# GAT sums on one core: one key one-hot in four on ScalarE, a longer gather ring laid over x, and the row split on VectorE

**Profiler page.** How to read it: one execution, slowest core, us unless ns; L and a number is a source line. 1 busy time by engine, 2 the same in 40 slices (tenths; PEclk the granted TensorE clock), 3 DMA queues, 4 the chain that set the end, 5 groups by cost and what they waited for, 6 DMA issues and landing times. The chain is left out here.

```text
span 2468.9 us, 50956 instructions
## 1 busy us (share of the span) xinstructions
PE 1790.2 (73%) x18592; PEld 1305.5 (53%) x18592; DVE 1705.2 (69%) x5447; ACT 526.4 (21%) x920; POOL 925.6 (37%) x859
## 2 busy tenths in 40 slices
PE   3777689588748429563899875739998665699886
PEld 1333444243324228562777755627776555477765
DVE  7999711511251564688999848889998478899874
ACT  6444300211130100101333220013332200233221
POOL 2000000000010000571877727727777276477760
PEclk9999999798869855555999975569999755699987
DMA  1333300000000022683444418924443287244430
GB/s 73 112 112 115 125 1 1 0 1 0 1 0 0 7 98 69 194 273 101 114 117 115 116 50 219 287 65 116 116 116 103 72 250 233 72 120 116 112 84 27
DMA packets 130428, 241.03 MB, mean 98 GB/s; under 512 B 35487, under 2 KB 47950, under 8 KB 129358
## 3 DMA queue, kind: packets, MB, share of 16 engines
q1 hardware_dynamic: 85758, 173.53, 22.6%
q0 software_dynamic: 25440, 45.06, 7.6%
q10 hardware_dynamic: 19056, 20.23, 2.8%
HBM read 201.91 MB, written 36.82 MB: 97 GB/s over the span
## 5 line engine op out<-in xcount | busy, mean ns | idle before, releaser
L1335 POOL DMA_INDIRECT sum_ring<-h_tab,gather_row x720 | 783.5, 1088 | 373.8 <-issue 237.0
L1740 PE MATMUL psum<-sum_key_hot,sum_lo_coef 128*128 128x200 bf16 x3456 | 398.0, 265 | 63.2 <-issue 40.2
L1703 PE MATMUL psum<-sum_table,nodes 128*81 128x240 f32 x1800 | 424.3, 370 | 0.0
L1740 PEld LDWEIGHTS psum<-sum_key_hot,sum_lo_coef 128*128 128x128 f16 x3456 | 333.1, 116 | 123.0 <-DVE sum_key_hot L1476 55.7
L1633 ACT ACTIVATE sum_table<-psum 128x500 f32<-128x500 f32 x432 | 253.6, 587 | 604.1 <-PE psum L1740 598.4
L1476 DVE TENSOR_SCALAR sum_key_hot<-iota_key,scan_b 128x200 bf16<-128x200 bf16 x1728 | 362.9, 279 | 27.5 <-PE psum L1740 26.1
L1659 PE MATMUL psum<-as_parts,sum_table 128*128 128x25 bf16 x7344 | 231.5, 183 | 153.1 <-DVE sum_table L1379 152.4
L1466 DVE TENSOR_TENSOR sum_lo_coef<-sum_lo_hot,coef 128x512 f16<-128x512 f16 x864 | 322.3, 412 | 0.1
L1659 PEld LDWEIGHTS psum<-as_parts,sum_table 128*128 128x128 bf16 x7344 | 211.9, 104 | 173.0 <-issue 172.9
L1703 PEld LDWEIGHTS psum<-sum_table,nodes 128*81 128x81 f32 x1800 | 253.9, 153 | 60.4
L475 PE MATMUL psum<-adj,parts 128*128 128x512 bf16 (+1 forms) x1225 | 249.8, 360 | 0.0
(11 more groups left out here) (325 smaller groups left out, 1745.0 us busy)
## 6 DMA issues: line engine op xcount, KB each, us to landing
sum_table<-e_lo SPq DMA_DIRECT2D x204, 384.0 KB
sum_lo_hot<-d_lo SPq DMA_DIRECT2D x216, 256.0 KB
d_lo<-adj_lo_hot SPq DMA_DIRECT2D x102, 256.0 KB
sum_ring<-h_tab,gather_row POOLq DMA_INDIRECT x720
attr<-in_attr ACTq DMA_DIRECT2D x6, 1088.0 KB
h_tab<-sum_table ACTq DMA_DIRECT2D x3, 1525.0 KB
xT<-in_xT ACTq DMA_DIRECT2D x1, 1562.5 KB, 7.6
temp<-in_x SPq DMA_DIRECT2D x6, 256.0 KB, 5.6
```

Of the source, the lines that this page charges most:

```text
L1335: nc.gpsimd.indirect_dma_start(out=ring[:, p % SLOTS, k, :], out_offset=None, in_=h_tab, in_offset=bass.IndirectOffsetOnAxis(ap=at, axis=0 ...
L1703: last = nc.tensor.matmul(psum[0:WIDE + 1, OUT_BANK + b % 2, 0:BATCH * REG], lhsT=nodes[:, h, 0:WIDE + 1], rhs=table[:, b % 2, h].rearrang ...
L1740: last = nc.tensor.matmul(to[:, :, at:at + WIN], lhsT=lo_coef[:, c % COEF_RING, part, :, k], rhs=key_hot[:, c % SUM_KEY_RING, k].rearrange ...
```

**Starting point.**

| what | before |
|---|---|
| median of 3 runs | 2471.67 us (2469.52 to 2472.34) |
| profiled execution | 2470.59 us, span 2468.9 us |
| PE busy | 1790.2 us (73%) |
| DVE busy | 1705.2 us (69%) |
| ACT busy | 526.4 us (21%) |
| POOL busy | 925.6 us (37%) |
| key one-hots (L1476, DVE) | 1728 instructions, 362.9 us |
| ring gathers (L1335, POOL) | 720 instructions, 783.5 us |
| copies to the table (L1633, ACT) | 432 instructions, 253.6 us |

**Reference program.**

```python
def _gat_conv(h_in, src, dst, eattr, W, a_src, a_dst, We, a_e, b, n_nodes):
    h = h_in @ W
    alpha_src = h @ a_src
    alpha_dst = h @ a_dst
    alpha_e = eattr @ We @ a_e
    alpha = alpha_src[src] + alpha_dst[dst] + alpha_e
    alpha = jax.nn.leaky_relu(alpha, NEG_SLOPE)
    m = jax.ops.segment_max(alpha, dst, num_segments=n_nodes)
    ea = jnp.exp(alpha - m[dst])
    denom = jax.ops.segment_sum(ea, dst, num_segments=n_nodes)
    coef = ea / denom[dst]
    out = jax.ops.segment_sum(h[src] * coef[:, None], dst, num_segments=n_nodes)
    return out + b
...
skip = x
h = _gat_conv(x, src, dst, eattr, W1, as1, ad1, We1, ae1, b1, n)
h = jax.nn.relu(h)
h = _gat_conv(h, src, dst, eattr, W2, as2, ad2, We2, ae2, b2, n)
h = jax.nn.relu(h)
h = _gat_conv(h, src, dst, eattr, W3, as3, ad3, We3, ae3, b3, n)
return h + skip
...
x = _layernorm(x + _L3_gnn_ref(x, edge_index, edge_attr_16, ...), axis=-1)
```

**Change tried.** Three things change in each GAT layer. The fourth key one-hot of every tabled quad is made by ScalarE, as the positive part of 1 - (key - iota)^2 in two activations; VectorE makes the other three. The gather ring has nine places in place of six; the three new ones lie over x, which is stored to DRAM before and loaded again, into the space of another tensor, in the last layer. The two subtractions that split the node rows go from GpSimd to VectorE, around the first one-hot of the picks, and GpSimd waits for its scatters after the gathers, not before them.

```diff
@@ -53,7 +53,8 @@
 SUPERS = QUADS // SUPER
 TABLED = SUPERS * RUN * RUNS_IN_SUPER
 PAIRS = SUPERS * (RUNS_IN_SUPER - 1)
-SLOTS = 6
+SLOTS = 9
+OWN_SLOTS = 6
 ROW = 3 * (WIDE + 1) + 1
 PAIR_BANK = 6
 BATCH = 12
@@ -169,6 +170,7 @@
     e_coef = dram("e_coef", [EP])
     e_lo = dram("e_lo", [EP], BF16)
     h_tab = dram("h_tab", [NP, ROW], BF16)
+    d_xT = dram("d_xT", [P, NP])
 
 
     xT = sb("xT", [P, NP])
@@ -894,6 +896,10 @@
     nodes = sb("nodes", [P, NT, WIDE + 1])
     gather_row = sb("gather_row", [P, SUPERS, RUNS_IN_SUPER - 1, 4 * GATHERED], I32)
     iota_place = sb("iota_place", [P, WIN])
+    hi_flat = sb("hi_hot", [P, CH * NT], U8)
+    hi_hot = hi_flat[:].rearrange("p (c h) -> p c h", h=NT)
+    x_last = hi_flat[:].bitcast(F32)[:, 0:NP]
+    x_kept, x_back = sem("x_kept", True), sem("x_back", True)
     weights = {k: sb("sb_" + k, list(t[k].shape)) for k in t
                if k.startswith(GAT_WEIGHTS) and not k.startswith("b_gat") and k != "w_gat2"}
     coef = sb("coef", [P, 2, CH], F16)
@@ -919,10 +925,12 @@
             wxx_zeroed = sem("wxx_zeroed")
             bias_landed = sem("bias_landed")
             lo_ready = sem("lo_ready")
+            iota_made = sem("iota_made")
             lo_stored = sem("lo_stored")
 
             @block.sync
             def _(sp):
+                sp.dma_start(d_xT, xT[:]).then_inc(x_kept, 16)
                 for dst, src in ((hi_k[:], d_hi), (passes_i[:], d_passes), (src_sl[:], t["src_sl"]),
                                  (src_cl[:], t["src_cl"])):
                     sp.dma_start(dst, src).then_inc(loaded, 16)
@@ -944,7 +952,7 @@
                 nc.gpsimd.iota(iota_row[:], [[1, P]], base=0, channel_multiplier=0,
                                allow_small_or_imprecise_dtypes=True)
                 nc.gpsimd.iota(iota_key[:], [[1, KEYS]], base=0, channel_multiplier=0,
-                               allow_small_or_imprecise_dtypes=True)
+                               allow_small_or_imprecise_dtypes=True).then_inc(iota_made, 1)
                 nc.gpsimd.iota(iota_place[:], [[1, WIN]], base=-WIN, channel_multiplier=0,
                                allow_small_or_imprecise_dtypes=True)
 
@@ -1021,7 +1029,6 @@
     pen_last = gb("pen_last", [P, CH], BF16)
     not_loop = gb("not_loop", [P, CH], BF16)
     loop_share = gb("loop_share", [P, CH])
-    hi_hot = gb("hi_hot", [P, CH, NT], U8)
     link_rows = gb("link_rows", [1, 4, P])
     crow = gb("crow", [1, P + 2])
     col = gb("col", [P, 1])
@@ -1238,6 +1245,7 @@
             sem(f"gat{l}_{k}") for k in ("leading_made", "rest_made", "middle_made", "parts_split", "rows_stored",
                                          "coef_copied"))
         gathered = [sem(f"sum{l}_gathered{k}") for k in range(SLOTS)]
+        off_made, last_key_made = sem(f"sum{l}_off_made"), sem(f"sum{l}_last_key_made")
         picks_made, pair_built = sem(f"sum{l}_picks_made"), sem(f"sum{l}_pair_built")
         landed = sem(f"sum{l}_landed")
         lo_landed = [sem(f"sum{l}_lo_landed{k}") for k in range(LO_GROUPS)]
@@ -1255,12 +1263,19 @@
             row_f = kb("sum_row_f", [1, QUADS])
             row_tabled = kb("sum_row_tabled", [1, TABLED], I32)
             row_pair = kb("sum_row_pair", [1, GATHERED * PAIRS], I32)
-            ring = kb("sum_ring", [P, SLOTS, 4 * GATHERED, ROW], BF16)
+            own_ring = kb("sum_ring", [P, OWN_SLOTS, 4 * GATHERED, ROW], BF16)
+            x_ring = xT[:].bitcast(BF16)[:, 0:(SLOTS - OWN_SLOTS) * 4 * GATHERED * ROW].rearrange(
+                "p (s c e) -> p s c e", c=4 * GATHERED, e=ROW)
+
+            def ring(slot):
+                return own_ring[:, slot] if slot < OWN_SLOTS else x_ring[:, slot - OWN_SLOTS]
+
             pick_hot = kb("sum_pick_hot", [P, 2, 4 * GATHERED, WIN], BF16)
             pick_coef = kb("sum_pick_coef", [P, 2, 2, 4 * GATHERED, WIN], F16)
             lo_hot = kb("sum_lo_hot", [P, LO_GROUPS, 2, P, 4], F16)
             lo_coef = kb("sum_lo_coef", [P, COEF_RING, 2, P, 4], F16)
             key_hot = kb("sum_key_hot", [P, SUM_KEY_RING, 4, KEYS], BF16)
+            key_off = kb("sum_key_off", [P, 2, KEYS], BF16)
             table = kb("sum_table", [P, 2, NT, BATCH, REG])
 
             flat = table[:].rearrange("p a h j w -> p (a h j w)")
@@ -1286,6 +1301,9 @@
                         sp.wait_ge(lo_used, i * 4 + (k + 1))
                         sp.dma_start(lo_rep[:, k, :], e_lo[bass.ds(i * (4 * HALF * P) + k * HALF * P, HALF * P)]
                                      .partition_broadcast(P)).then_inc(pick_landed[k], 16)
+                if l == len(LAYERS) - 1:
+                    sp.wait_ge(as_moved, 1)
+                    sp.dma_start(x_last, d_xT).then_inc(x_back, 16)
                 passes = sp.value_load(passes_i[0:1, 0:1], min_val=1, max_val=passes_most)
                 with sp.Fori(0, passes) as s:
                     for g in range(TABLED // 2):
@@ -1294,7 +1312,7 @@
                         sp.dma_start(lo_hot[:, g % LO_GROUPS].rearrange("p a j k -> p (a j k)"),
                                      d_lo[tabled_quad(2 * g) // 2]).then_inc(lo_landed[g % LO_GROUPS], 16)
                     sp.wait_ge(pass_done, 4)
-                    for made, most in ((key_made, 4 * TABLED), (parts_made, 2 * TABLED), (built, TABLED),
+                    for made, most in ((key_made, 3 * TABLED), (off_made, TABLED), (last_key_made, TABLED), (parts_made, 2 * TABLED), (built, TABLED),
                                        (copied, TABLED), (contracted, BATCHES), (added, ADDS), (prepared, 14),
                                        (picks_made, 2 * PAIRS), (pair_built, PAIRS)):
                         sp.wait_ge(made, most)
@@ -1310,12 +1328,7 @@
 
             @block.gpsimd
             def _(pool):
-                nc.gpsimd.memset(row_parts[:, :, ROW - 1:ROW], 0.0)
-                pool.wait_ge(leading_made, 1)
-                nc.gpsimd.tensor_tensor(row_rest, nodes[:], part_of_row(0), ALU.subtract).then_inc(rest_made, 1)
-                pool.wait_ge(middle_made, 1)
-                nc.gpsimd.tensor_tensor(part_of_row(2), row_rest, part_of_row(1), ALU.subtract
-                                        ).then_inc(parts_split, 1)
+                nc.gpsimd.memset(row_parts[:, :, ROW - 1:ROW], 0.0).then_inc(parts_split, 1)
                 pool.wait_ge(asad_made, 1)
                 for k in range(NT):
                     nc.gpsimd.indirect_dma_start(
@@ -1323,7 +1336,7 @@
                         in_=asad[:, k, 1:2], in_offset=None).then_inc(scattered, 16)
                 pool.wait_ge(rows_made, 1)
                 nc.gpsimd.memset(acc[0:WIDE + 1, 0, :], 0.0).then_inc(acc_zeroed, 1)
-                pool.wait_ge(scattered, 16 * NT)
+                pool.wait_ge(x_kept, 16)
                 pool.wait_ge(rows_stored, 16)
                 passes = pool.value_load(passes_i[0:1, 0:1], min_val=1, max_val=passes_most)
                 with pool.Fori(0, passes) as s:
@@ -1333,11 +1346,12 @@
                         for k in range(4 * GATHERED):
                             at = gather_row[:, p // (RUNS_IN_SUPER - 1), p % (RUNS_IN_SUPER - 1), k:k + 1]
                             nc.gpsimd.indirect_dma_start(
-                                out=ring[:, p % SLOTS, k, :], out_offset=None, in_=h_tab,
+                                out=ring(p % SLOTS)[:, k, :], out_offset=None, in_=h_tab,
                                 in_offset=bass.IndirectOffsetOnAxis(ap=at, axis=0)
                                 ).then_inc(gathered[p % SLOTS], 16)
                     for k in range(SLOTS):
                         pool.wait_ge(gathered[k], 16 * 4 * GATHERED * len(range(k, PAIRS, SLOTS)))
+                    pool.wait_ge(scattered, 16 * NT)
                     nc.gpsimd.dma_reset()
                     pool.sem_inc(pass_done, 1)
                     pool.wait_ge(next_pass, s + 1)
@@ -1390,9 +1404,13 @@
                     nc.vector.tensor_reduce(as_cl[:, bass.ds(c, HALF)], picked, AX, ALU.add
                                             ).then_inc(summed, 1)
 
+                dve.wait_ge(leading_made, 1)
+                nc.vector.tensor_tensor(row_rest, nodes[:], part_of_row(0), ALU.subtract).then_inc(rest_made, 1)
                 dve.wait_ge(pick_landed[0], 16)
                 one_hot(0)
-
+                dve.wait_ge(middle_made, 1)
+                nc.vector.tensor_tensor(part_of_row(2), row_rest, part_of_row(1), ALU.subtract
+                                        ).then_inc(parts_split, 1)
 
                 with dve.Fori(0, TIMES - 1) as i:
                     for k in range(4):
@@ -1472,7 +1490,7 @@
                     q = tabled_quad(c)
                     if c >= SUM_KEY_RING:
                         dve.wait_ge(built, c - SUM_KEY_RING + 1)
-                    for k in range(4):
+                    for k in range(3):
                         nc.vector.tensor_scalar(key_hot[:, c % SUM_KEY_RING, k], iota_key[:],
```

(27 more changed lines are left out.)

**Forecast.** VectorE was taken to pace the sums, with TensorE the next bound at about 250 us a layer. Gains of 26 to 27 us a layer, some 78 in all, less perhaps 8 for transfers and gathers, gave 2402 us (2378 to 2432).

**After the run.** The edit saved 2.7% of the run time.

The changed kernel took 2406.05 us, the median of 4 runs (2397.39 to 2409.84), against 2472.01 us (2469.52 to 2475.28) before: a ratio of 0.9727, with a 95% interval of 0.9699 to 0.9756. The profiled execution of the changed kernel took 2397.39 us (span 2395.7 us) and is the shortest of the four, so the differences between the two traces come to 73 us, some 7 us more than the medians say.

What follows compares the result with a forecast made beforehand.

Steps and rivals of the forecast that it cites:

- The one-hot in four on ScalarE: Sums of a layer: VectorE loses 26 us of work; TensorE then bounds the stage at about 250 us, so 16 us gained.
- The three places: Gather ring in the sums: 24 more gathers made ahead, 30 us; the 9.8 us of row waits and some slower clock go.
- The lead then lasts: Gather ring: 24 more gathers at 1.25 us fit GpSimd's 47.3 us wait, so TensorE's 9.8 us of row waits go.
- VectorE set the pace of the kernel before: Sums of a layer: VectorE, busy 247.5 of 276 us, was taken to set the pace of the quads.
- The sum of the sums: All three layers' sums: 26 to 27 us gained a layer, some 78 us in all.
- The row split: Ahead of the picks: two subtractions added to VectorE, against two one-hots stretched to about 3.5 us each; taken as even.
- The transfers of x: Store of x ahead of the loads, with more gathers against the picks' broadcasts: may cost 8 us.
- The two activations: ScalarE in the sums: 82.5 us of work in 276, so two activations of 200 columns a quad fit.
- The strongest way to a slower end: ScalarE's squares need another table: two 1.28 us loads a quad, pace near 3.8 us, kernel near 3300 us; slower overall 0.05.

**Why the prediction was right, and where it was off.**

**The cause.** The gain comes from two limits of the sums lifted together. Before, two chains ran nearly level there: VectorE's one-hots and products, and GpSimd's 240 gathers a layer, of which a ring of six places lets only 48 be made ahead. With the one-hot moved to ScalarE alone the kernel took 2476.86 us against 2465.03 on the same chip: nothing was gained, since the last pair still waited for the last gather, and VectorE's waits for TensorE rose from 26.1 to 105.4 us. Why it was 0.5% slower is open. With the three places alone it took 2444.61 us. With both, 2406.42 us: 58.6 us less than the 2465.03, where the parts add up to 8.6. The full change has a ratio of 0.9727 to the kernel before.

**The one-hot in four on ScalarE, forecast as 26 us of VectorE's work less a layer of which TensorE's own work would let 16 through.** The mechanism was right, the size a little large. With nine places, moving the one-hot shortened the three layers' sums from 814.9 to 771.0 us, 14.6 a layer. TensorE was forecast to bound a layer at about 250 us, counted on a stretch of 276 us; from the first to the last key product that layer took 280.7, so the 250 there means about 255. The changed kernel's layers took 253.9, 250.7 and 258.2 us. In layer two, with no wait for gathered rows, TensorE was busy 243.3 of 251 us.

**The three places, forecast as 10 to 11 us a layer from TensorE's waits for rows and the slower clock behind them.** Right, as far as the traces can tell: the places alone took the sums from 851 to 815 us, 12.0 a layer, up to 2 us of which may lie in the kept trace of the kernel before, an execution 5.6 us slower than the median on that chip. The clock is seen too: 0.83 in the last 20 us of layer one's stretch before, 1.00 from 1380 to 1430 us with the places alone.

**"The lead then lasts": with nine places, TensorE was to wait for rows no more.** This step missed. It rested on 1.25 us a gather, 30 us for 24 of them and 10.3 for the eight of a pair, about the shortest gather (0.94 us, and 0.30 to the next). The trace of the kernel before already had more: 206.9 us for 192 gathers and 0.30 us between them are 1.38 us each, 33 us for 24 and 11.0 for a pair. In the sums of the changed kernel a gather takes 1.40 to 1.43 us from one to the next, because nearly half of them last longer than 1.0 us where the shortest take 0.94, a few of them 2 to 3.5. So even with nine places the last gather of layer one ended 1.7 us before the last pair was multiplied, and TensorE waited 3.2 and 5.1 us in layers one and three. With eight places in the otherwise unchanged new kernel the sums rose to 264.4 us a layer, and the ratio from 0.9727 to 0.9832, about 26 us. Nine places put GpSimd level with TensorE, not ahead of it. The total hardly felt the miss, since the waits that were left came to 8.3 us in all three layers, of 35.5 before. The statement that VectorE set the pace of the kernel before holds for the middle of a layer only; its end was set by the gathers in all three.

**The sum of the sums.** 26 to 27 us a layer were forecast; the kernel with the one-hot moved and nine places, but the row split left on GpSimd, measured 26.7 ((851 - 771) / 3), and the full change's own profile 29.4. That profile is the shortest of its four runs, so the 2.7 us between the two are given no cause; by the medians the full change took 2406.05 us where 2402 were forecast.

**The row split, taken as even.** Right: alone it measured 1.0009 (0.9994 to 1.0024). VectorE's two subtractions cost 2 x 2.27 us a layer and bring two one-hots, stretched to 3.5 us beside GpSimd's, down to 0.61. The 20 us by which GpSimd starts its gathers earlier turned into a longer wait for a free place (47.3 to 64.5 us).

**The transfers of x, forecast as 8 us together with the gathers.** The waits were larger; what they cost in time is not shown. The store ahead of the weights' loads made VectorE wait 12.2 us for them where it had waited 9.5. The load in the last layer goes out just ahead of the scores' way through DRAM and stretched VectorE's wait there from 1.2 to 9.9 us; with that load moved behind the sums the wait was 1.2 us again. Together 2.7 + 8.7 = 11.4 us, where 8 were put down for these and the gathers. But with the load moved the kernel's ratio stayed at 0.9724, so whether the 8.7 us reach the kernel's time is not shown. How much the additional gathers beside the picks cost was not measured by itself.

**ScalarE.** The two activations fitted: 195.6 us busy in 254, and TensorE waited 0.6 and 0.7 us for ScalarE's one-hot in layers one and two. The strongest way to a slower end, a table load for each square, did not come: there are six loads in the whole program before and after.

**What to carry to other kernels.**

Where an engine with a bounded ring works beside the one that sets the pace, compute the time at which its last item can be ready, from the first freed place on and with the mean interval of the trace, not the shortest one. Where that end stands within a few us of the stage's end, as it did here, a faster partner gained nothing until the ring grew, and each change tried alone looked like a failure or a third of the gain. A large load is better put where no small, waited-for transfer follows at once: here that took 8.7 us out of one wait, though the kernel's time was not measurably shorter.

**What the runs showed of the hardware that was not expected.**

A gather of 128 rows by GpSimd takes 0.94 us at best with 0.30 us to the next, yet 1.37 to 1.43 us on average from one to the next in a layer's sums. The work of the sums alone does not explain it: in the kernel before, the 48 gathers of each layer that run ahead of them last 1.09 us on average, as do the 192 in them. The mean of the three layers' sums was 1.391, 1.393 and 1.400 us with all one-hots on VectorE (the kernel before, the row split alone, the three places alone), and 1.407 to 1.428 in the five kernels with one in four on ScalarE; its cause was not isolated.

A load of 1600 KB issued on one queue 0.4 us ahead of two stores of 384 and 24 KB on another held their completion for 10.6 us, where it takes 2.1 us without that load. With the load moved away, VectorE's wait behind these stores went from 9.9 back to 1.2 us.
